# Experts' entry: the first group's last product moved ahead of the second group's gate-up, and a one-column Silu ahead of the wait for the plan

### Which function is being tuned?

```
def _swiglu_ffn(x, wg, wu, wd):
    return jax.nn.silu(x @ wg) * (x @ wu) @ wd
...
top_w, top_i = jax.lax.top_k(probs, K)
top_w = top_w / jnp.sum(top_w, axis=-1, keepdims=True)
gate = jnp.zeros((N, E), dtype=x.dtype).at[jnp.arange(N)[:, None], top_i].set(top_w)
for e in range(E):
    routed = routed + _swiglu_ffn(x, Wg[e], Wu[e], Wd[e]) * gate[:, e:e + 1]
out = (shared + routed + x).reshape(B, S, d)
```

### What does the change do?

In turn 2 alone, the first one that has a group in its third stage, a second list `entry` is walked in place of `order`: there `out_rows` and `copy_out` of group 0 come ahead of the two halves of gate-up and Silu of group 1. VectorE's, SyncE's and GpSimd's own steps keep their order, since each has at most one of the steps that change places. On ScalarE a Silu of one column of the identity, into a tile that nothing reads, stands ahead of the wait for the plan.

```
+    table = sb("e_silu_table", [P, 1])
...
     order = [(3, "a"), (2, "a"), (2, "b"), (3, "b"), (1, "a")]

+    entry = [(3, "a"), (3, "b"), (2, "a"), (2, "b"), (1, "a")]
...
     def pipeline(**steps):
         for turn in range(NG + 2):
-            for stage, step in order:
+            for stage, step in (entry if turn == 2 else order):
...
+        nc.scalar.activation(table[:, :], ident[:, 0:1], ACT.Silu)
         act.wait_ge(mem["planned"], 8)
```

### Where does the old version spend its time?

The page is one execution under the profiler, slowest core; times in us unless marked ns, Lnnn a source line. Parts: engine busy times, 40 slices in busy tenths (PEclk is TensorE's granted clock), DMA queues, the critical chain, the costliest instruction groups (busy, mean ns, idle before and its releaser), DMA issues.

```text
span 1020.4 us, 17472 instructions
## 1 busy us (share of the span) xinstructions
PE 822.1 (81%) x3870; PEld 554.4 (54%) x3870; DVE 708.9 (69%) x2020; ACT 539.8 (53%) x1170; POOL 688.3 (67%) x734
## 2 busy tenths in 40 slices
PE   6999999999367888878778876338888887887838
PEld 3555555555233554545445534227777776666637
DVE  3999999999698879889787663614444444444448
ACT  4777777777166665756656632113333333333348
POOL 3999999999710127677776677736777777777720
PEclk9999999999669989999999897759999999998969
DMA  5433433442160001111111139223444444444269
GB/s 197 152 123 127 156 128 123 139 148 82 40 142 0 1 9 51 41 40 43 45 43 41 46 131 423 104 67 100 111 111 111 108 108 108 112 111 106 78 252 343
DMA packets 82458, 112.30 MB, mean 110 GB/s; under 512 B 12368, under 2 KB 53712, under 8 KB 81360
## 3 DMA queue, kind: packets, MB, share of 16 engines
q1 hardware_dynamic: 63952, 80.69, 24.8%
q0 software_dynamic: 13312, 28.47, 8.4%
q10 hardware_dynamic: 5120, 2.30, 1.2%
HBM read 76.28 MB, written 35.13 MB: 109 GB/s over the span
## 4 chain that ended last, share of the span: by engine, by line
POOL 19%; PE 18%; issue 13%; DVE 11%; ACT 8%; DMA 2%; ACTq 1%; POOLq 0%; SPq 0%; DVEq 0%
POOL ys L1341 9%; POOL xs L1027 9%; PE ps_out L1370 5%; DVE hT L1521 3%; PE ps_ln_out L1393 2%; DVE arena L1086 2%; POOL ln_rstd L1003 2%; DVE arena L1089 1%; ACTq L1286 1%; PE ps_out L779 1%; PE ps_out L1365 1%; PE ps_out L1367 1%; ACT wide L942 1%; ACT arena L892 1%; ACT arena L902 1%
## 5 line engine op out<-in xcount | busy, mean ns | idle before, releaser
L1341 POOL DMA_INDIRECT ys<-wide,e_dest x224 | 214.6, 958 | 88.9 <-issue 54.9
L1027 POOL DMA_INDIRECT xs<-scatter_rows,r_slot_int x192 | 196.4, 1023 | 76.3 <-issue 53.6
L208 POOL TENSOR_TENSOR x_weighted<-x_T,x_exp 128x512 f32<-128x512 f32 x128 | 163.1, 1275 | 27.9 <-ACT x_exp L200 27.9
L162 PE MATMUL ps_logit<-x_T,tok_wT_sb 128*128 128x512 f32 x256 | 131.7, 597 | 0.0
L1370 PE MATMUL ps_out<-arena,wide 128*128 x384 | 104.0, 413 | 29.3 <-ACT half_x_hi L1406 20.6
L1414 ACT ACTIVATE wide<-ps_out 128x256 f32<-128x256 f32 x112 | 42.7, 383 | 130.5 <-PE ps_out L1370 100.6
L154 PEld LDWEIGHTS ps_xT<-ident,x_in 128*128 128x128 f32 x512 | 64.6, 142 | 76.1 <-issue 75.6
L180 ACT ACTIVATE x_T<-ps_xT 128x512 f32<-128x512 f32 x128 | 76.4, 597 | 53.1 <-PE ps_xT L154 53.1
L1370 PEld LDWEIGHTS ps_out<-arena,wide 128*128 128x128 f32 x384 | 72.8, 202 | 51.6 <-issue 43.0
L170 PE MATMUL ps_logit<-x_max_bias,x_minus 128*128 128x512 f32 x192 | 98.6, 595 | 0.9 <-ACT x_max_bias L187 0.9
L233 DVE TENSOR_REDUCE x_max<-ps_logit 128x32 f32<-128x512 f32 x128 | 87.5, 683 | 13.8 <-PE ps_logit L162 13.7
(11 more groups left out here) (252 smaller groups left out, 1806.9 us busy)
## 6 DMA issues: line engine op xcount, KB each, us to landing
x_in<-in_x SPq DMA_DIRECT2D x32, 1024.0 KB, 5.3
e_rows<-xs SPq DMA_DIRECT2D x192, 70.0 KB
arena<-ys SPq DMA_DIRECT2D x16, 768.0 KB, 15.2
arena<-in_gu SPq DMA_DIRECT2D x4, 2048.0 KB
xs<-p_zeros SPq DMA_DIRECT2D x4, 1120.0 KB, 12.7
arena<-in_down SPq DMA_DIRECT2D x4, 1024.0 KB
ys<-wide,e_dest POOLq DMA_INDIRECT x224
xs<-scatter_rows,r_slot_int POOLq DMA_INDIRECT x192
```

The lines of the kernel that those rows point to most:

```text
L162: nc.tensor.matmul(psL[v % R][:, :], wT[:, :], xT[:, v, :], start=True, stop=True)\
L208: nc.gpsimd.tensor_tensor(xe[:, v % R, :], xT[:, v, :], ex[:, v % R, :], ALU.mult)\
L1027: nc.gpsimd.indirect_dma_start(out=xs, out_offset=bass.IndirectOffsetOnAxis(ap=sli[:, q, k:k + 1], axis=0), in_=rows[:, q, k // K, :], in_ ...
L1341: pool.indirect_dma_start(out=ys, out_offset=bass.IndirectOffsetOnAxis(ap=dest[:, q, n:n + 1], axis=0), in_=yb[:, q, n, :], in_offset=None ...
```

### What were the times without the change?

| what | value |
|---|---|
| time, median of 3 | 1022.0 us (1021.55 to 1024.85) |
| profiled execution, own time | 1022.23 us |
| its span | 1020.4 us |
| TensorE, share of the span | 822.1 us, 81% |
| GpSimd, share of the span | 688.3 us, 67% |
| GpSimd scatters of ys (L1341) | 224, mean 958 ns, first start 692.2 us, last 976.1 us |
| GpSimd's idle time before them put down to "issue" | 54.9 us, 175 times |

### Faster or slower?

About level: a run takes 0.31% more time than it did.

The changed kernel takes 1025.68 us (median of 21 runs), the kernel before 1022.94 us in the same comparison (21 runs). The ratio is 1.0031, 95% interval 1.0022 to 1.0039, which is 3.2 us on 1022.94 us; the two medians themselves lie 2.74 us apart, inside that interval. The forecast of 1023.0 us had the sign and a third of the size.

A forecast was written before the change was run, and what follows sets the result against it. TensorE's turns were taken to bound the kernel until 829 us, then GpSimd's scatters; early Silu 0 us, a lag of 1.0 us carried to the end: 1022.0 + 1.0 = 1023.0 us, range 1020.4 to 1024.7 us.

The forecast's parts named there:

- neither engine had a reserve: Behind the entry, TensorE's turn and GpSimd's group of four scatters both take 5.07 us, so neither can catch up.
- the early first scatter is idled away: Group 0's scatter moves from 692.23 to about 690.0 us; GpSimd idles the 2.2 us gained away ahead of group 1.
- the gate-up of group 1 starts 1.3 to 2.1 us later: At the entry, it waits about 1.3 us for group 0's last product, perhaps also for part of 0.9 us issue.
- group 1 is then only about 1 us late: Group 1's hidden-row turning and group 2's gate-up follow about 1 us later; GpSimd then runs about 1 us behind.
- the early Silu is worth nothing: At group 0, the 1.28 us table load delays only the first Silu; the second waits for TensorE: gain 0 us.
- The way to the other side: Scatters pace TensorE's turn through freed buffers, so it recovers its delay; 2.2 us gain stays, 1019.8 us; no separate chance given.

### Why was the prediction wrong?

Measured was a ratio of 1.0031 (1.0022 to 1.0039), 3.2 us slower; forecast were 1023.0 us, 1.0 us slower, and at most 1024.7 us. The forecast added to a median of 1022.0 us from three runs; over 21 runs the kernel before took 1022.94 us, so 0.9 us of the distance is the base and the rest the lag.

**The main cause is the reordering: TensorE starts the gate-up of group 1 about 2.2 us later, so group 1 reaches GpSimd 2.1 us later, and GpSimd, which scatters one group right behind the other from there on (some 0.30 us between scatters), carries the delay to the end.** In the text that follows the entry is the stretch from TensorE's first turning of rows to the first scatter of group 1. With the reordering alone the kernel took 1025.46 us, a ratio of 1.0029; its entry took 20.75 us, against 18.54 us before and 20.63 us with the full change.

**That neither engine had a reserve: right but for 0.3 us.** The forecast set TensorE's turn of 5.07 us against four scatters of 0.96 us with 0.31 us of issue each, for which it also wrote 5.07 us (its figures give 5.08; from group 1 to group 23 a group took GpSimd 5.06 us in both kernels). The lag was 2.29 us at group 2 and 2.32 us at group 23. At group 24, where only the kernel before lost 0.3 us, it fell to 2.01 us, and nothing more was caught up. The chain of waits went over to GpSimd at 730 us and not at 829 us, which changed nothing in the lag.

**That the early first scatter is idled away: right.** It came at 690.39 us instead of 692.23, close to the forecast 690.0 us, and GpSimd then stood idle for 4.44 us ahead of group 1. With the first scatter held back until the gate-up of group 1 was done, it started 2.8 us later in the entry and the scatter of group 1 came no later (20.36 us after the entry's start against 20.63).

**That the gate-up of group 1 starts 1.3 to 2.1 us later: just missed.** It started 2.37 us later, 2.18 us without the 0.19 us by which the whole entry was later: 1.38 us of product, 0.68 us behind it in which TensorE reads the numbers of the experts whose weights group 1 needs, and 0.12 us of a longer wait ahead of it. The forecast had allowed for the second only with a "perhaps".

**That group 1 is then only about 1 us late: wrong. This is the step that failed.** The forecast let the turning of the hidden rows of group 1 and the gate-up of group 2 follow about 1 us later, and gave no reason why only half of the delay should be left. Some of it did fall away: before, the last product of group 0 and the turning of new rows stood ahead of that turning, which left group 1 about half a microsecond to spare (its multiplication ended at 691.08 us, the turning began at 691.60). With the change the turning began at 693.51 us, 1.91 us later. But the gate-up of group 2, behind which the last product of group 1 stands in TensorE's list, lost the half microsecond again: 0.96 us of issue stood ahead of it, against 0.56 us of idle time at that place before, and it came 2.36 us later. By the kernel's order this issue is the reading of the experts' numbers of group 2; no run tested that one. Term mis-sized: 1 us, measured 2.1 us. With the numbers of group 1 read early, in the time in which TensorE waits for VectorE anyway, the entry became 1.26 us shorter, 0.25 us of it by a clock that rose sooner in that execution. It was then 0.83 us longer than before, or 1.08 us without that sooner clock, about the forecast's 1 us: the reading that came into the open is what the forecast sized wrongly. That kernel took 1023.48 us, a ratio of 1.0016, but with one slow late gate-up (see below) where the full change had six, so its time does not show the entry's part alone.

**A term that the forecast lacked: slow gate-ups in the late groups.** In the profiled executions the changed kernel lost another 1.11 us between the first scatter of group 1 and that of the last group. Behind the mixed groups TensorE runs ahead of GpSimd and stalls. Behind six stalls of 1.81 to 2.63 us its clock was granted at the lower level for a while, and these gate-ups took 3.50 to 3.67 us instead of 1.99; before, four did, with 3.07 to 3.42 us. When seven turnings of the identity that nothing reads were added to each late turn, so that TensorE hardly stalled, no gate-up was slow, and that stretch took 274.47 us with the change and 274.65 us without. So in the profiled executions the 3.5 us are 2.1 us of entry, 1.1 us of scatters and 0.3 us elsewhere. For the times the second term is not shown: with the added turnings the change costs 2.0 us by the ratios to the kernel before (1.0016 and 0.9997) but 3.2 us by the medians (1024.55 and 1021.32 us). Whether the entry's lag itself brings the additional slow gate-ups stays open: three kernels whose entry was 1.8 to 2.2 us longer had six, but one profile each is shown, and the change with the numbers read early, 0.8 us longer, had one.

**That the early Silu is worth nothing: right, within what the runs resolve.** Alone it took 1022.24 us, a ratio of 1.0003 (0.9993 to 1.0012). The load of 1.28 us moved into ScalarE's wait for the plan, but the second Silu of group 0 waited for TensorE both before (1.23 us) and after (2.06 us). The Trainium skill's page "ScalarE activation tables: per-element evaluation and per-set limits", section "What a function is on this engine", prices a change of table set at one load of 1283 ns; the trace agrees with 1.28 us.

**The way to the other side did not come about.** It had TensorE recover its delay, for 1019.8 us. TensorE recovered nothing: its gate-up was 2.36 us late at group 2 and still 2.32 us late at group 8 (725.47 us against 723.15).

### What carries over to other kernels?

At the entry of a pipeline whose last engine has no reserve, look at when the second group is ready, not the first: an earlier first store is worth nothing if the engine then waits, and whatever is put in front of the second group's work delays everything behind it. Follow the delayed group's own path to its end before counting on time that it might win back. A register read that stood behind busy work, here that of the experts' numbers, can come into the open when steps are swapped; place it where the engine waits anyway.

### What did the runs show of the hardware that was not expected?

Two stalls of TensorE of nearly one length, 2.59 and 2.63 us, in the same place of two nearly equal programs, ended differently: at a granted clock of 1.00 the gate-up behind the one took 1.99 us, and in a stretch granted at 0.60 on average the gate-up behind the other took 3.50 us. Nor did all the shorter ones end alike: 2.10 us in the kernel before left the clock at full, 1.81 us in the changed kernel did not. What decides it was not found. Added work that nobody reads cost nothing that the runs resolve: with seven turnings of the identity a turn no gate-up was slow and only one or two stalls over 1 us were left, and the kernel before did not become slower (0.9997, 0.9984 to 1.0010).

Reading the experts' numbers of a group, two packed words, into TensorE's registers cost 0.68 us in the open behind the moved product. Moved into a wait it left no idle time at that place, and the wait did not grow (1.02 us against 1.01). The 0.96 us of issue ahead of the next gate-up may be the same reading, which no run tested.
